# The block-diagonal copy of K made by SBUF-to-SBUF DMAs from SyncE in place of VectorE copies

**Profiler page.** One profiled execution on the slowest core, in us unless ns is written; L12 is line 12 of the kernel. 1 busy time (PEld: TensorE's weight loads), 2 busy tenths in 40 slices (PEclk: granted clock), 3 DMA queues, 4 the chain that ended last, 5 costly groups with the idle time before them and its releaser, 6 DMA issues.

```text
span 178.0 us, 4012 instructions; the slowest of 8 cores (174.1 to 178.0 us)
## 1 busy us (share of the span) xinstructions
PE 149.7 (84%) x1580; PEld 116.0 (65%) x1580; DVE 134.7 (76%) x251; ACT 112.2 (63%) x185; POOL 77.4 (43%) x82
## 2 busy tenths in 40 slices
PE   0255999999999989999998949977966993999993
PEld 0251787668787766677776737754745773788993
DVE  0049548275999999999969999999999779527532
ACT  2056656932549989978894889991778986107000
POOL 8062036870044154447543336975176489330000
PEclk9999999999999999999999999999998798799999
DMA  4999993550027100656506404541012733376322
GB/s 42 272 312 314 284 336 118 103 133 0 0 57 160 30 0 6 145 96 132 104 0 158 85 2 103 108 151 59 0 61 52 154 83 131 92 174 209 118 88 90
DMA packets 21139, 20.30 MB, mean 114 GB/s; under 512 B 2608, under 2 KB 15408, under 8 KB 21120
## 3 DMA queue, kind: packets, MB, share of 16 engines
q1 hardware_dynamic: 19936, 17.62, 37.3%
q0 software_dynamic: 1184, 2.43, 6.2%
HBM read 7.45 MB, written 4.19 MB: 65 GB/s over the span
## 4 chain that ended last, share of the span: by engine, by line
DVE 44%; PE 36%; issue 10%; DMA 5%; ACT 3%; SPq 0%; DVEq 0%
PE ps_p L313 18%; PE ps_a L313 11%; DVE kd L647 11%; DVE split L591 6%; DVE mx L664 6%; DVE ex L671 5%; DMA ot<-in_k_w_t 5%; DVE kt L632 5%; DVE weights L696 4%; PE ps_v L279 2%; PE ps_a L353 2%; DVE wk L584 2%; DVE inv L682 2%; PE ps_s L288 1%; DVE inv L688 1%
## 5 line engine op out<-in xcount | busy, mean ns | idle before, releaser
L795 POOL TENSOR_TENSOR weights<-ex,inv 128x512 f32<-128x512 f32 x16 | 20.1, 1259 | 56.3 <-DVE inv L688 56.3
L313 PE MATMUL ps_p<-split,wo 128*128 128x512 f32 (+1 forms) x168 | 37.7, 375 | 3.1 <-DVE split L591 2.4
L487 ACT ACTIVATE pt<-weights 32x512 f32<-32x512 f32 x60 | 37.5, 625 | 0.5
L313 PE MATMUL ps_p<-split,wk 128*128 128x512 f32 x144 | 37.3, 410 | 0.3 <-DVE split L591 0.3
L313 PEld LDWEIGHTS ps_p<-split,wo 128*128 128x128 f32 x168 | 28.6, 195 | 10.0 <-issue 3.4
L313 PEld LDWEIGHTS ps_p<-split,wk 128*128 128x128 f32 x144 | 27.2, 195 | 9.8 <-DVE split L591 2.4
L647 DVE COPY kd<-kt 32x512 f32<-32x512 f32 x64 | 27.5, 429 | 1.5
L353 PE MATMUL ps_a<-pt,vs 128*32 128x128 f32 x512 | 18.1, 283 | 8.9 <-issue 8.1
L353 PEld LDWEIGHTS ps_a<-pt,vs 128*32 128x32 f32 x512 | 13.8, 112 | 12.7 <-issue 12.7
L476 ACT ACTIVATE ex<-ex 128x512 f32<-128x512 f32 x16 | 10.1, 633 | 17.1 <-DVE ex L671 17.1
L327 PE MATMUL ps_s<-kd,kt 128*32 128x128 f32 x512 | 18.1, 284 | 1.3 <-DVE kd L647 1.0
(11 more groups left out here) (60 smaller groups left out, 212.8 us busy)
## 6 DMA issues: line engine op xcount, KB each, us to landing
xs<-in_x SPq DMA_DIRECT2D x3, 1024.0 KB, 17.7
out<-xs SPq DMA_DIRECT2D x12, 256.0 KB, 2.2
oc<-ot SPq DMA_DIRECT2D x45, 64.0 KB, 2.3
kt_in<-ks SPq DMA_DIRECT2D x22, 64.0 KB, 2.5
oc<-ot POOLq DMA_DIRECT2D x19, 64.0 KB, 2.6
ot<-in_k_w_t SPq DMA_DIRECT2D x4, 256.0 KB, 9.2
xs<-in_x SPq DMA_DIRECT2D x4, 256.0 KB, 9.7
oc<-in_o_w_t SPq DMA_DIRECT2D x1, 1024.0 KB, 16.9
```

The lines of the kernel that those rows point to most:

```text
L313: last = nc.tensor.matmul(bank[:, p % 2, 0:t1 - t0], w[:, a, i, P * c:P * c + P], split[:, slot, d, i, t0:t1], start=(i == 0 and a == d), ...
L487: last = nc.scalar.activation(pt[rows, q % 2, :, :, 32 * pair:32 * pair + 32].rearrange("p g u f -> p u g f"), turned[rows, q % 2, :].rear ...
L795: nc.gpsimd.tensor_tensor(prob[:, r, :].rearrange("p (n j) -> p n j", j=H), ex[:, r, :].rearrange("p (n j) -> p n j", j=H), inv[:, r, :].u ...
```

**Timings so far.**

| | us |
|---|---|
| median of 3 runs | 178.86 |
| lowest and highest of them | 178.66, 182.19 |
| span of the profiled execution, slowest core (1) | 178.0 |
| spans of the eight cores | 174.1 to 178.0 |
| TensorE busy, matmul | 149.7 (84%) |
| VectorE busy | 134.7 (76%) |
| ScalarE busy | 112.2 (63%) |
| GpSimd busy | 77.4 (43%) |
| chain that ended last | VectorE 44%, TensorE 36%, issue 10%, DMA 5% |

**Computes.**

```python
def modulated_linear(x, s, aff_w, aff_b, w, b):
    style = s @ aff_w.T + aff_b
    w_mod = w[None, :, :] * style[:, None, :]
    demod = jax.lax.rsqrt(jnp.sum(w_mod * w_mod, axis=2) + EPS)
    w_mod = w_mod * demod[:, :, None]
    return jnp.einsum('bni,boi->bno', x, w_mod) + b
# x: (32, 512, 512) f32, s: (32, 256); H = 16 heads of D = 32
kx = modulated_linear(x, s, k_aff_w, k_aff_b, k_w, k_b)
kx = kx.reshape(B, N, H, D)
q = k = v = kx
scores = jnp.einsum('bnhd,bnjd->bnhj', q, k) / math.sqrt(D)
A = jax.nn.softmax(scores, axis=-1)
out = jnp.einsum('bnhj,bnjd->bnhd', A, v).reshape(B, N, F)
out = modulated_linear(out, s, o_aff_w, o_aff_b, o_w, o_b)
return x + out
```

**Patch.** For each step SyncE issues four DMAs, one for each token group, from `kt` to `kd`, 32 partitions with 2 KB each; the 64 VectorE copies are gone. `kd` is laid out with the group ahead of the pairs, so that what one partition receives is one run of 2 KB, and the matmul reads four blocks of 64 columns at a stride. SyncE takes the copies in one order with its regroupings and stores. TensorE waits for the landing of the step's four DMAs, and a `kt` slot is rewritten only once the DMAs that read it have landed.

```diff
@@ -125,7 +125,7 @@
         ks = sb("ks", [P, C, N])
         kt_in = sb("kt_in", [P, 2, H, P])
         kt = sb("kt", [P, P, H])
-        kd = sb("kd", [P, 2, PAIRS, G, BLK])
+        kd = sb("kd", [P, 2, G, PAIRS, BLK])
         vs = sb("vs", [P, Q * OCT, P])
         ex = sb("ex", [P, 2, 512])
         mx = sb("mx", [P, 2, 32])
...
@@ -155,7 +155,7 @@
             consts_loaded aff_k_loaded aff_o_loaded wo_loaded zeroed
             style_k_ps style_o_ps var_k_ps var_o_ps wk_squared wo_squared wk_hi wk_lo wo_hi wo_lo
             padded parts_ps parts_out factors_k factors_o root_k root_o split_hi split_lo proj_ps proj_out
-            kt_ready kd_ready s_ps v_ps max_ready shifted exp_ready sum_ready inv_ready inv_masked
+            kt_ready s_ps v_ps max_ready shifted exp_ready sum_ready inv_ready inv_masked
             prob_ready turned pt_ready vs_ready av_ps ot_ready x_biased out_ready last_ready stored""".split()
         s = {name: ctx.enter_context(nc.semaphore(name)) for name in names}
 
...
@@ -168,6 +168,7 @@
         kt_landed = sems("kt_landed", B)
         oc_landed = sems("oc_landed", B + 1)
 
+        kd_landed = sems("kd_landed", 2)
         kt_pool = sems("kt_pool", B)
         oc_pool = sems("oc_pool", B + 1)
 
...
@@ -194,6 +195,11 @@
         def kt_dma(eng, b, hh, g):
             return eng.dma_start(kt_in[32 * g:32 * g + 32, b % 2, hh:H:HC, :],
                                  k_of[b][32 * hh:32 * hh + 32, :, P * g:P * g + P])
+
+        def kd_dma(eng, q, g):
+            rows, k = slice(32 * g, 32 * g + 32), q % Q
+            return eng.dma_start(kd[rows, q % 2, g, :, :].rearrange("p n f -> p (n f)"),
+                                 kt[rows, QT * k:QT * k + QT, :].rearrange("p t h -> p (t h)"))
 
         def oc_dma(eng, b, hh, g):
             return eng.dma_start(oc[32 * hh:32 * hh + 32, :, P * g:P * g + P],
...
@@ -227,6 +233,16 @@
                 for hh, g in KT_SP[b]:
                     kt_dma(sp, b, hh, g).then_inc(kt_landed[b], DMA)
 
+            def diagonal(q):
+
+                if q == 0:
+                    sp.wait_ge(s["zeroed"], 1)
+                sp.wait_ge(s["kt_ready"], q + 1)
+                if q >= 2:
+                    sp.wait_ge(s["s_ps"], q - 1)
+                for g in range(G):
+                    kd_dma(sp, q, g).then_inc(kd_landed[q % 2], DMA)
+
             def regroup_out(b):
 
                 sp.wait_ge(s["ot_ready"], Q * b + Q)
...
@@ -251,11 +267,27 @@
                 sp.dma_start(out_v[b, c][:, t0:t1], xs[:, b, c, t0:t1]).then_inc(s["stored"], DMA)
 
             load()
-            for b in range(3):
-                regroup_k(b)
+            regroup_k(0)
+            diagonal(0)
+            diagonal(1)
+            regroup_k(1)
+            for q in range(2, 6):
+                diagonal(q)
+            regroup_k(2)
+            diagonal(6)
+            diagonal(7)
             regroup_out(0)
+            diagonal(8)
+            diagonal(9)
             regroup_k(3)
-            for b in range(1, B):
+            diagonal(10)
+            diagonal(11)
+            regroup_out(1)
+            for q in range(12, NQ):
+                diagonal(q)
+            for p in STORES[1]:
+                store(p)
+            for b in range(2, B):
                 regroup_out(b)
                 for p in STORES[b]:
                     store(p)
...
@@ -318,7 +350,7 @@
             def scores(q):
 
                 k = q % Q
-                pe.wait_ge(s["kd_ready"], q + 1)
+                pe.wait_ge(kd_landed[q % 2], (q // 2 + 1) * G * DMA)
                 if q >= 2:
                     pe.wait_ge(s["shifted"], q - 1)
                 for u in range(OCT):
...
@@ -327,7 +359,7 @@
                         last = nc.tensor.matmul(
                             ps_s[32 * pair:32 * pair + 32, q % 2, P * u:P * u + P],
                             kt[:, tok:tok + 2, :].rearrange("p t h -> p (t h)"),
-                            kd[:, q % 2, 4 * u + pair, :, :].rearrange("p g f -> p (g f)"), start=True, stop=True)
+                            kd[:, q % 2, :, 4 * u + pair, :], start=True, stop=True)
                 last.then_inc(s["s_ps"], 1)
 
             def values(q):
...
@@ -629,27 +661,10 @@
                     dve.wait_ge(kt_pool[b], len(KT_POOL[b]) * DMA)
                 if q >= Q:
                     dve.wait_ge(s["v_ps"], q - Q + 1)
+                    dve.wait_ge(kd_landed[q % 2], (q // 2 - 1) * G * DMA)
                 nc.vector.tensor_copy(kt[:, QT * k:QT * k + QT, :],
                                       kt_in[:, b % 2, :, QT * k:QT * k + QT].rearrange("p h t -> p t h")
                                       ).then_inc(s["kt_ready"], 1)
-
-            def diagonal(q, groups):
-
-                k = q % Q
-                if groups[0] == 0:
-                    if q == 0:
-                        dve.wait_ge(s["zeroed"], 1)
-                    if q >= 2:
-                        dve.wait_ge(s["s_ps"], q - 1)
-                    dve.wait_ge(s["kt_ready"], q + 1)
-                for g in groups:
-                    rows = slice(32 * g, 32 * g + 32)
-                    last = nc.vector.tensor_copy(
-                        kd[rows, q % 2, :, g, :],
-                        kt[rows, QT * k:QT * k + QT, :].rearrange("p t h -> p (t h)").rearrange(
-                            "p (n f) -> p n f", n=PAIRS))
-                if groups[-1] == G - 1:
-                    last.then_inc(s["kd_ready"], 1)
 
             def by_token(tile):
                 return tile.rearrange("p (n j) -> p n j", j=H)
...
@@ -736,37 +751,26 @@
             for i in range(C):
                 split_low("k", 2, i)
             heads_together(0)
-            diagonal(0, range(G))
             add_eps(1, ps_s[:, 0, :], "var_o_ps", "factors_o")
             inverse_root(1, "root_o", "factors_o")
             heads_together(1)
-            diagonal(1, range(G))
             for q in range(NQ):
 
 
-                ahead = q + 2 < NQ
                 if q - 1 in OUT_SPLITS:
                     for i in range(C):
                         split_low("o", OUT_SPLITS[q - 1], i)
                 maxima(q)
-                if 0 < q < NQ - 1:
-                    diagonal(q + 1, (3,))
                 shift(q)
                 if q > 0:
                     turn(q - 1)
                 for i in X_SPLITS.get(q, ()):
                     split_low("k", B - 1, i)
-                if ahead:
+                if q + 2 < NQ:
                     heads_together(q + 2)
                 sums(q)
-                if ahead:
-                    diagonal(q + 2, (0,))
                 inverses(q)
-                if ahead:
-                    diagonal(q + 2, (1,))
                 mask_inverses(q)
-                if ahead:
-                    diagonal(q + 2, (2,))
 
             turn(NQ - 1)
             spread_last()
```

**Outcome.** Change in run time: +6.7%.

| | before | after |
|---|---|---|
| median of all runs, us | 179.03 | 191.12 |
| lowest and highest, us | 178.66, 182.19 | 190.74, 191.86 |
| span of the profiled execution (slowest core), us | 178.0 (core 1) | 190.1 (core 2) |
| TensorE busy, idle in that span, us | 149.7, 28.3 | 154.0, 36.1 |
| VectorE busy, us | 134.7 | 106.6 |

The changed kernel takes 1.0665 times the time of before, with a 95% interval of 1.0615 to 1.0716: slower by 6.7%. Some runs on this chip are lengthened by a lower clock on one half of it; every ratio in this document leaves them out, so a ratio need not be the quotient of the medians beside it.

A forecast was written before the change was run, and what follows sets the result against it. VectorE and TensorE were taken to share the bound from 44 to 140 us. The terms summed as 178.9 - 5 + 3.6 + 3 + 1.5 + 1 = 183 us, range 176.5 to 189.

The forecast's parts named there:

- 8.1 us of waits for copies in its sum: TensorE's waits in the sum: 1.5 us in the first two steps, 3.6 us in the seventh, 3 us at later regroupings.
- VectorE and TensorE share the bound: From 44 to 140 us: removing 27.5 us of VectorE copies gains about 5 us, nearly all after 98 us.
- An issue costs 0.6 us and a transfer lands after 2.3 us: On SyncE's queue: a block-diagonal copy takes 2.4 us to issue and 2.3 us to land, 4.7 us in all.
- Step 6, the seventh: A regrouping occupies SyncE until 78.2 us, the copy lands at about 82.9 us, and the scores wait 3.6 us.
- The next regroupings together add 3 us: After the seventh step: the same collision at the next regroupings, which copies ahead of them also move, adds 3 us.
- The first two steps lose 1.5 us: At the start of the steps: the copies have no lead there, which loses 1.5 us.
- Between the first two steps and the seventh nothing is lost: Steps 2 to 5: two steps of lead hide a copy's 4.7 us unless the queue is occupied; no loss entered.
- The last part loses 1 us: Regrouping of the third batch's outputs, now behind the last copies and four stores, loses about 1 us.
- The strongest way to the other side that was named, issues of 0.4 us: SyncE's issues: 0.4 us each, collisions mostly hidden, about 175 us; chance of faster by over 2% was 0.17.

**Why the forecast of 183 us was right in its direction and too low.**

The changed kernel takes 191.1 us for 179.0 us, 1.0665 times the time (1.0615 to 1.0716). The forecast was 183 us, 176.5 to 189.

**The main cause** is SyncE's queue. It serves one issue of about 0.6 to 0.8 us at a time in program order, and the block-diagonal copies stand in it behind regroupings of 12 issues each. TensorE waits 19.6 us for copies, most of it for data that was there long before: in step 2, the third of the sixteen steps, the data was together at 44.5 us and the first of its four issues came at 55.5 us, in step 6 at 77.6 and 84.5 us. Between 37 and 148 us SyncE's five regroupings took 44.6 us and the 64 issues of the copies about 40 us more; in the kernel before the same five regroupings took 41 us, with only four stores beside them. Three runs show it. With the same transfers issued by GpSimd, ahead of its own work, the kernel took 0.985 times the time of before (0.967 to 1.003). With nine transfers fewer in each of four regroupings, and the copies where the change put them, it took 1.0015 times that time, while the same cut in the kernel before changed nothing (1.0021). With the copies moved ahead of the regroupings, or into their middle, on the same queue, TensorE's wait for copies fell to 5.5 us, but the regroupings came late in their turn and the time stayed (190.2 us, 1.056, interval 1.029 to 1.083). In that run SyncE made 44 issues of 29.5 us between 70.4 and 102.5 us, with hardly a pause.

The forecast had 8.1 us of waits for copies in its sum (1.5, 3.6 and 3 us). Measured were 19.6 us and another 1.1 us that the profile books elsewhere: 6.1 us of the 12.6 us between lie in step 2, where the forecast has nothing, 1.7 in step 6 and 4.9 in later steps.

Point by point:

- *VectorE and TensorE share the bound, so that removing 27.5 us of copies gives only about 5 us, nearly all of it after 98 us.* Right in kind, and in size at the lower end of what was measured: with the copies left out and nothing in their place the kernel took 0.960 times the time of before (0.948 to 0.972), 7.1 us less, by the interval 5.0 to 9.3. In its trace 6.3 of the 8.0 us that the sixteen steps gained lie after 97 us of the kernel before. Its steps 6 to 8 stand 5.55 us apart, which TensorE's own work sets, as between steps 7 and 8 of the kernel before.
- *An issue costs 0.6 us and a transfer lands after 2.3 us.* Right: 0.59 us (507 to 2125 ns, median 591) and 2.0 us.
- *Step 6, the seventh, finds SyncE taken by the regrouping of the third batch and loses 3.6 us.* Right in mechanism, low in size: 5.33 us. The regrouping took 9.67 us there and not 8.3, and it began late, since earlier steps had slipped.
- *The next regroupings together add 3 us.* Too small: steps 8, 10 and 12, behind the next three regroupings, waited 1.54, 3.61 and 1.14 us, 6.3 us in all. Step 15, which no regrouping holds up, waited another 1.59 us.
- *The first two steps lose 1.5 us, for want of lead.* Right: the scores of step 1 waited 0.33 us for their copy and those of step 0 about 1.1 us. The profile puts the 1.1 us down to VectorE, and so they are not in the 19.6 us; but the only instruction of VectorE that these scores need had ended at 40.6 us, the last of the four transfers was issued at 39.3 us and took 2.0 us to land, and the scores started at 41.45 us.
- *Between the first two steps and the seventh nothing is lost.* This is the step that failed, and it was not even written down: two steps of lead were to hide a copy unless the queue was taken, and where it was taken was looked for from step 6 on. SyncE's program puts the regrouping of the second batch ahead of the copy of step 2. The forecast has 0 us there, and the wait was 6.10 us, the longest of all; it stayed, at 6.3 us, when the later regroupings were cut short.
- *The last part loses 1 us.* From the last scores to the end it took 42.4 us after and 41.8 us before. The projections in it ran at a slower clock and took about 2 us more, so that no cost of the queue is seen there.
- *Nothing was put down for the clock.* TensorE's busy time rose by 4.3 us. Right after the idle times of 6.1 and 5.3 us the 32 scores matmuls ran at 1.2 GHz and took 1.94 us for 1.08 us, so these two waits cost more than themselves. About 2 of the 4.3 us lie elsewhere, in the last projections, and those need not come from the change: a kernel with VectorE's copies met the same slower clock there (see the last section).

The sum with the measured terms, all of the slowest core's profile: 178.0 us, plus 19.6 us of waits for copies, plus 4.3 us of slower clock, less 11.8 us of other idle time that went, is 190.1 us. It closes by construction, since the 11.8 us are what was left over. How much of the 11.8 us is VectorE's relief and how much is idle time that only fell into the new waits, the profile does not say; the run without copies gives 7.1 us for the relief. A second account fits: between the changed kernel with short regroupings and the one without copies lie 4.1% of the time of before or 7.4 us, and the waits for the copy that were left are 6.3 and 1.1 us.

Two rivals are out as causes of the 12 us. The new layout alone took 1.0013 times the time of before (0.9973 to 1.0053). The transfers' own path, their four issues and the landing, has a price, but a smaller one: with GpSimd issuing them the kernel took 177.9 us and without any copies 173.1 us on the same chip, and TensorE waited 4.5 us for copies, most of it in the first and the last step. That takes back 4.7 of the 7.1 us of VectorE's relief, and it does not make the kernel slower than before. The strongest way to the other side that was named, issues of 0.4 us, did not come: they took 0.59 us.

**What to carry to other kernels.**

An engine that only issues DMAs has a budget too: count its issues, 0.6 to 0.8 us each here, and write down for each transfer when its data is ready, what stands ahead of it in program order and when it is needed, from the first step on. Do the sum for each stretch and not only for the whole, where it came to 85 of 111 us here. Where it nearly fills the stretch, what is moved ahead makes something else late; the one other order that was tried did so. Give the transfers to an engine with idle time, as was done here, or make fewer and larger ones (not tried). Expect little even then: with GpSimd as the issuer the whole exchange of copies for transfers came to a ratio of 0.985, whose interval reaches 1.003. And the relief of one of two engines that share the bound is worth only what the other one lets through, here 7 us for 27.5 us of work.

**What the runs showed of the hardware.**

GpSimd issued the 64 transfers of the copy at 498 ns each in the median, less than SyncE's 591 ns, and they landed after 2.0 us from either, counted from the start of the issue. "DMA: Bandwidth & Descriptors" of the Trainium skill (Issuing engines are not separate DMA queues) says that starting transfers from several engines saves only the issuing time, usually small beside the transfer. That the landing stayed at 2.0 us agrees. The issuing time was not small in this kernel: taking 64 issues, about 40 us in all, out of the queue of SyncE, where they stood in turn with the regroupings, took the kernel from 1.0665 times the time of before to 0.985.

GpSimd's normalization of 128 x 512 numbers took 1259 ns in the mean in the kernel before, 1260 ns with the new layout alone, and 1061 ns both in the changed kernel and in the one that only left the VectorE copies out. So it is VectorE's copies that slow it, by 0.2 us in each step. In the kernel before GpSimd sat idle for 56.3 us in front of these instructions and VectorE waited for them for 1.2 us in all, so this counted for little.

In its last projections (174 to 190 us) the slowest core of the changed kernel was granted 0.81 of the clock with no idle time ahead of them, and 24 matmuls took 3.37 us for the 3.04 us of the kernel before, where the granted clock was 1.00. That is neither 1.2 nor 2.4 GHz, nor a mixture of them: it is 0.81 in each of the pieces 174 to 178, 178 to 182 and 182 to 184 us. Core 3 was granted 0.81 from 174 to 187 us as well. Cores 0 and 1 of the same die were granted 1.00 from 174 to 182 us, with the same matmuls at 3.04 us, each core by its own time. "TensorE: Matmul & The Clock Gate" of the Trainium skill (Part 1, the note on the peak-current limiter) has a third state of 13/16, or 0.81, that takes the whole die. The 0.81 agrees with it; that cores 0 and 1 ran at 1.00 does not. It is not owed to the change: the kernel with VectorE's copies and only the new layout was granted 0.81 from 165.6 to 168.7 us, again with 24 matmuls at 3.37 us, and the one without copies from 159.5 to 162.5 us, while in the profiled kernel before these matmuls took 3.04 us on every core. Why it comes in one execution and not in another is open.
